# A routed feed-forward stage with 23 sorted tiles per half, zero rows written between row loads, and results stored from ScalarE's queue

## The chip, the cores and the metric

The kernel runs on one core of one Trainium2 chip. The metric is the device time of one execution in microseconds (us). "Before" was executed three times without a profile and once with it.

## The reference

A residual stream x of 4 x 512 tokens, 256 wide, passes six stages: feed-forward 0, attention 0, feed-forward 0 again, feed-forward 1, attention 1, feed-forward 1 again. Only the feed-forward stages are touched by the change. Each has a shared part and 8 experts, of which a token uses two:

```python
xf = layernorm(x)                                  # 2048 tokens x 256
scores = sigmoid(xf @ gate_w.T)                    # layer 1: softmax
topk_w, topk_idx = top_k(scores, 2)                # weights normalised over the two
h = silu(xf @ wg[e].T) * (xf @ wu[e].T)            # wg, wu: 176 x 256 for each expert e
all_out[e] = h @ wd[e].T                           # 256 wide
routed = sum of the two chosen all_out[e][token], each by its weight
x = x + 0.5 * (shared(xf) + routed)
```

## The kernel before

`ffn_phase` runs one feed-forward stage; it is called four times, as f0, f2, f3 and f5 (the name of its semaphores). The tokens are 16 blocks of 128, in B = 4 chunks of four blocks, and in two halves of HB = 8 blocks. Each engine has its own program, written out by hand; the only links between engines are semaphores.

**Sorting.** For each chunk, TensorE computes the router's logits, VectorE chooses the two experts (`choose`), weighs them (`weigh`) and works out the rows (`address`, which sets `idx_made`), and GpSimd scatters the normalised rows into a DRAM buffer `sorted_x` of the half (`scatter`, 8 indirect DMAs a chunk). Each expert has a region there. The last tile of an expert is filled up with zero rows: `pad(h)` on SyncE's queue (SP) reads 8 row numbers from `pad_row` and issues 8 DMAs of 128 rows each. `make_table` on VectorE counts, for a half, how many tiles of 128 rows each expert has, and writes the table `tab` of tile owners and first rows. After `address_results` the places of the results are known too.

**The tile loop.** A half has MTILES = 24 tiles, worked on as PAIRS = 12 pairs; i counts the pairs of both halves, 0 to 23. For a pair the work goes from SP (`load_rows`: two table reads and two DMAs) to TensorE (`turn_rows`, line 501, transposes into `misc`), ScalarE (line 675, copy to the high part), VectorE (line 922, low part), TensorE (`expand`, lines 68 to 70, into `pair_b`), ScalarE (line 681, silu), VectorE (line 927, product), TensorE (`turn_hidden`, line 525, into `bank`), ScalarE (line 687), VectorE (line 932), TensorE (`contract`, into `pair_a`), ScalarE (line 693, copy to `ysb`, which sets `y_kept`; the trace calls this buffer `f_hid`) and at last to `store_results` on SP, which writes the pair to `sorted_y` and sets `y_stored`. The engines are staggered: in its step i TensorE issues `turn_rows(i + 1)`, `expand(i)`, `turn_hidden(i - 1)`, `contract(i - 2)`. ScalarE's step i is `xt_hi` of pair i, silu of i - 1, the copy of `bank` for i - 2, and the copy to `ysb` for i - 3. VectorE's step i is `xt_lo` of i, the product of i - 1, the low part of i - 2, and then extra work: the routing of the last chunk in steps 2 to 7, and from step 15 on `combine` of one block of the first half, which waits for rows that GpSimd's `gather(0)` brings back from `sorted_y`.

**Who waits for whom around the change.** `gather(0)` waits until all 12 stores of the first half have landed. SP issues `store_results(i - 6)` behind `load_rows(i)`. Between the halves SP issues `pad(1)` and then waits (`rows_ready(1)`) for the pads, the table and the scatters, before `load_rows(12)`:

```python
for i in range(PAIRS):
    load_rows(i)
    if i >= 6:
        store_results(i - 6)
pad(1)
rows_ready(1)
for i in range(PAIRS, 2 * PAIRS):
    load_rows(i)
    store_results(i - 6)
```

After the loop the last chunk's shared part runs: its first silu (line 635) writes a buffer that shares memory with `ysb` and so waits for all stores.

Of the kernel before, what the change touches and what calls it, by code (L numbers as in the profile page):

```python
# [16 lines left out]
P = 128  # L17
D = 256
# [19 lines left out]
MTILES = 24  # L38
PAIRS = MTILES // 2
# [22 lines left out]
T_CUM, T_STEP, T_TILE, T_ROW, T_BASE = 0, 64, 72, 96, 120  # L62
T_COLS = 128
# [111 lines left out]
def ffn_phase(nc, sh, name, layer, dram, out, first, last):  # L175
# [6 lines left out]
    with ExitStack() as ctx:  # L182
# [145 lines left out]

        with nc.Block() as block:
            @block.sync  # L330
            def _(sp):
                def load_rows(i):
# [3 lines left out]
                    for j in range(2):  # L336
# [4 lines left out]
                def store_results(i):  # L341
                    h, m = i // PAIRS, 2 * (i % PAIRS)
                    sp.wait_ge(y_kept, i + 1)
                    sp.dma_start(sh.sorted_y[h][m * P:(m + 2) * P].rearrange("(j p) d -> p j d", p=P),
                                 ysb[:, i % 2]).then_inc(y_stored[i % 2], 16)
# [35 lines left out]
                for i in range(2 * PAIRS - 6, 2 * PAIRS):  # L381
                    store_results(i)
# [38 lines left out]
            def _(pe):  # L421
# [72 lines left out]
                def turn_rows(i):  # L494
                    pe.wait_ge(xrow_loaded[i % XROWS], 32 * (i // XROWS + 1))
                    if i >= 1:
                        pe.wait_ge(xlo_made, i)
                    for j in range(2):
# [6 lines left out]
                def expand(i, owners):  # L505
# [3 lines left out]
                    for j in range(2):  # L509
# [8 lines left out]
                def turn_hidden(i):  # L518
# [3 lines left out]
                    for j in range(2):  # L522
# [6 lines left out]
                def contract(i, owners):  # L529
# [3 lines left out]
                    for j in range(2):  # L533
# [33 lines left out]
                for i in range(2 * PAIRS):  # L567
                    h, m = i // PAIRS, 2 * (i % PAIRS)
                    if i == PAIRS:
                        pe.wait_ge(tab_made, 2)  # L570
                    owners.append([pe.value_load(tab[0:1, h, 0, m + j:m + j + 1], min_val=0, max_val=E - 1)
                                   for j in range(2)])
# [13 lines left out]
                    if i == 4:  # L586
# [18 lines left out]
            def _(act):  # L605
# [64 lines left out]
                for i in range(2 * PAIRS + 3):  # L670
                    if i < 2 * PAIRS:
                        act.wait_ge(xt_made, i + 1)
                        if i >= 2:
                            act.wait_ge(g_made, i - 1)
                        act.activation(xt_hi[:, i % 2], sh.misc[:], ACT.Copy).then_inc(xhi_made, 1)  # L675
                    m = i - 1
                    if 0 <= m < 2 * PAIRS:
# [1107 lines left out]
```

## Time and profile before

| | |
|---|---|
| median of three executions | 1722.87 us (1718.9 to 1726.45) |
| profiled execution | 1719.89 us |
| its span, first to last instruction | 1718.1 us |
| mean granted TensorE clock | 0.906 of full speed |
| TensorE / VectorE / ScalarE / GpSimd busy | 83% / 59% / 45% / 21% |

The span lies 1.8 us below the execution's own time. The four tile loops begin at 107, 678, 940 and 1562 us, each some 110 us long. A timeline gives for each instruction (or run of equal ones) its start, its length, its engine, its line and operation, and in brackets how long the engine had been idle and what released it. SPq is SyncE's queue.

### The profile page before, as it was taken

Reading aid. Unit: us, or ns where it says so; the run is one execution under the profiler, and the core shown is the slowest. Engines: PE = TensorE matmul, PEld = TensorE weight load, DVE = VectorE, ACT = ScalarE, POOL = GpSimd, SP = SyncE. Lnnn points to the kernel's source line nnn. Section 1 sums busy time; section 2 is a strip of 40 time slices with the busy share of each in tenths; the row PEclk is TensorE's granted clock in tenths of the full one; section 3 lists DMA queues with packets and bytes.
Section 4 is the critical chain, followed back from the end, with each engine's and each line's share of the span. In section 5 each row is a group of like instructions: output and inputs, shape, how many; then the busy total and the mean of one; then the engine's idle time right before and its main releaser. Section 6 shows DMA issues by size and latency. Waiting matters only on the chain. (4 is left out here: it accounts for less than half of the span.)

```text
span 1718.1 us, 27379 instructions
## 1 busy us (share of the span) xinstructions
PE 1427.3 (83%) x8396; PEld 1030.9 (60%) x8396; DVE 1011.0 (59%) x2620; ACT 766.4 (45%) x1439; POOL 353.6 (21%) x328
## 2 busy tenths in 40 slices
PE   4689956999999866998688998779899888789897
PEld 2479944444444455997566988533434333678896
DVE  5765545656554176655676645477667652775454
ACT  3444432545454443544443544226565664444442
POOL 0411342210110023133221132220110100221133
PEclk9899986889998888999799999769999997899999
DMA  5425426505220133452331452355132201332443
GB/s 179 142 90 158 148 88 113 75 7 75 37 41 2 55 115 108 142 175 83 118 131 56 136 176 89 78 60 75 27 50 39 38 2 47 122 98 83 151 148 117
DMA packets 107417, 157.75 MB, mean 92 GB/s; under 512 B 17232, under 2 KB 77920, under 8 KB 107280
## 3 DMA queue, kind: packets, MB, share of 16 engines
q1 hardware_dynamic: 93008, 121.90, 28.2%
q0 software_dynamic: 14272, 34.10, 6.2%
q8 instruction: 77, 1.26, 0.3%
q14 instruction: 60, 0.49, 0.1%
HBM read 75.59 MB, written 54.53 MB: 76 GB/s over the span
## 5 line engine op out<-in xcount | busy, mean ns | idle before, releaser
L1446 ACT ACTIVATE a_probs<-pair_b 128x512 f32<-128x512 f32 (+3 forms) x512 | 234.3, 514 | 170.2 <-PE pair_b L1276 98.8
L398 POOL DMA_INDIRECT sorted_x<-rows,f_idx x128 | 131.9, 1030 | 453.3 <-DVE f_idx L778 419.2
L1269 PE MATMUL pair_b<-a_q_stack,a_k_stack 64*128 64x512 f32 (+3 forms) x512 | 191.6, 450 | 22.7 <-DMA a_q_stack<-a_max_lo 12.7
L410 POOL DMA_INDIRECT f_arena<-sorted_y,f_y_idx x128 | 123.0, 961 | 299.3 <-issue 174.1
L1256 PE MATMUL pair_a<-a_k_stack,a_q_stack 62*128 62x512 f32 (+3 forms) x334 | 148.1, 475 | 17.7 <-DVEq L1518 12.1
L68 PE MATMUL pair_a<-f_ws_hi,f_hid_hi 128*128 128x256 f32 x288 | 93.0, 323 | 65.4 <-DVE x L845 24.8
L1199 POOL TENSOR_TENSOR a_context<-a_heads,a_rden 128x512 f32<-128x512 f32 x32 | 40.8, 1276 | 501.3 <-ACT a_rden L1460 501.3
L68 PE MATMUL pair_b<-f_wr_hi,f_xt_hi 128*128 x384 | 135.8, 354 | 0.0
L1290 PE MATMUL bank<-a_probs,a_v_one 128*32 128x512 f32 (+3 forms) x1024 | 127.9, 575 | 5.3 <-ACT a_heads L1453 5.3
L641 ACT ACTIVATE f_hid_hi<-f_hid 128x512 fp32r<-128x512 f32 x72 | 45.5, 631 | 186.5 <-DVE f_hid L827 186.5
L70 PE MATMUL pair_b<-f_wr_hi,f_xt_lo 128*128 x384 | 127.4, 332 | 0.0
L69 PE MATMUL pair_b<-f_wr_lo,f_xt_hi 128*128 x384 | 127.1, 331 | 0.0
L1531 DVE TENSOR_REDUCE a_neg_max<-pair_a 128x1 f32<-128x512 f32 x170 | 110.1, 678 | 27.5 <-PE pair_a L1256 26.3
L68 PE MATMUL pair_b<-x_hi,f_ws_hi 128*128 128x512 f32 x288 | 121.7, 423 | 2.0 <-DVE f_ws_lo L865 2.0
L1269 PEld LDWEIGHTS pair_b<-a_q_stack,a_k_stack 64*128 64x128 f32 x512 | 84.1, 196 | 64.9 <-ACT a_probs L1446 40.5
L1256 PEld LDWEIGHTS pair_a<-a_k_stack,a_q_stack 62*128 62x128 f32 x334 | 63.9, 202 | 94.7 <-issue 37.0
L68 PE MATMUL pair_a<-f_wr_hi,f_hid_hi 88*128 x384 | 116.6, 304 | 4.3 <-ACT f_hid L693 4.3
L69 PE MATMUL pair_b<-x_lo,f_ws_hi 128*128 128x512 f32 x288 | 116.9, 406 | 0.0
L70 PE MATMUL pair_b<-x_hi,f_ws_lo 128*128 128x512 f32 x288 | 115.7, 402 | 0.0
L70 PE MATMUL pair_a<-f_wr_hi,f_hid_lo 88*128 x384 | 108.2, 282 | 0.0
L69 PE MATMUL pair_a<-f_wr_lo,f_hid_hi 88*128 x384 | 107.9, 281 | 0.0
L922 DVE TENSOR_TENSOR f_xt_lo<-misc,f_xt_hi 128x512 fp32r<-128x512 f32 x96 | 66.2, 689 | 66.1 <-ACT f_xt_hi L675 65.6
(248 smaller groups left out, 3452.4 us busy)
## 6 DMA issues: line engine op xcount, KB each, us to landing
f_arena<-sorted_x SPq DMA_DIRECT2D x192, 128.0 KB, 2.1
sorted_y<-f_hid SPq DMA_DIRECT2D x96, 256.0 KB, 2.1
f_arena<-in_routed SPq DMA_DIRECT2D x32, 608.0 KB, 3.9
sorted_x<-zero SPq DMA_DIRECT2D x64, 128.0 KB, 1.7
a_q_stack<-a_qk_hi SPq DMA_DIRECT2D x64, 128.0 KB, 4.2
a_k_stack<-a_qk_hi SPq DMA_DIRECT2D x64, 128.0 KB, 4.6
f_arena<-in_shared SPq DMA_DIRECT2D x18, 384.0 KB, 3.9
a_q_stack<-a_qk_lo SPq DMA_DIRECT2D x32, 128.0 KB, 5.1
```

The costliest lines, as they stand in the source:

```text
L68: pe.matmul(out, w_hi, x_hi, start=start, stop=False, skip_group_check=skip)
L69: pe.matmul(out, w_hi, x_lo, start=False, stop=False, skip_group_check=skip)
L70: return pe.matmul(out, w_lo, x_hi, start=False, stop=stop, skip_group_check=skip)
L398: pool.indirect_dma_start(out=sh.sorted_x[k // HB], out_offset=bass.IndirectOffsetOnAxis(ap=idx[:, s, k:k + 1], axis=0), in_=sh.rows[:, c ...
L410: pool.indirect_dma_start(out=got[:, k % GOT, s], out_offset=None, in_=sh.sorted_y[h], in_offset=bass.IndirectOffsetOnAxis(ap=y_idx[:, s, ...
L641: act.activation(hid_hi[:, k % 2], hid[:, k % 2], ACT.Copy).then_inc(hid_hi_made, 1)
L922: dve.tensor_tensor(xt_lo[:, i % 2], sh.misc[:], xt_hi[:, i % 2].bitcast(F32), ALU.subtract).then_inc(xlo_made, 1)
L1256: pe.matmul(out[:, 0:end], stack[0][rows, b % 2, 2 * g + pair, q * P:(q + 1) * P], stack[1][rows, b % 2, 2 * g + pair, 0:end], start=True, ...
L1269: ins = pe.matmul(ps_scores[n % RING][:, lo:S], stack[1][rows, b % 2, 2 * g + pair, k * P:(k + 1) * P], stack[0][rows, b % 2, 2 * g + pair ...
L1290: ins = pe.matmul(ps_o[32 * j:32 * (j + 1), lo:S], v_one[:, b % 2, k, HG * g + j], probs[:, (2 * k + j % 2) % PROBS, j // 2, lo:S], start= ...
L1446: act.activation(probs[:, u % PROBS, half, lo:S], ps_scores[n % RING][:, lo:S], ACT.Exp, scale=float(HD) ** -0.5).then_inc(b_taken, 1)
L1531: dve.tensor_reduce(out, got, AX.X, ALU.max, negate=True).then_inc(a_taken, 1)
```

## The change

1. MTILES becomes 2 * HB + E - 1 = 23, PAIRS stays 12. The last pair of each half has one tile: `tiles(i)` gives 1 there, and transposes, matmuls, copies, the load and the store of that pair are half as large. The block of zeros beyond the regions, written at the start, has 7 tiles and not 8 per half.
2. `pad(1)` is cut into four pieces of two DMAs, each behind `load_rows(i)` for i = 7 to 10. `pad(0)` stays whole.
3. `store_results(i - 4)` is issued by ScalarE in its step i, behind the silu of pair i - 1 and ahead of the copy of `bank`. SP stores nothing.
4. The routing of the last chunk: `rank_rows` on TensorE in step 3, not 4; `weigh` and `address` on VectorE in step 4, not 5; `make_table` in 5, not 6; `address_results` in 6, not 7. `choose` stays in step 3.

```diff
-MTILES = 24
-PAIRS = MTILES // 2
+MTILES = 2 * HB + E - 1
+PAIRS = (MTILES + 1) // 2
...
+        def tiles(i):
+
+            return 1 if i % PAIRS == PAIRS - 1 else 2
...
-                    for j in range(2):
+                    for j in range(tiles(i)):
                         r = sp.value_load(tab[0:1, h, 1, m + j:m + j + 1], min_val=0, max_val=SORTED_ROWS - P)
...
-                def pad(h):
+                def pad(h, first_one, n):
 
                     sp.wait_ge(pad_made, h + 1)
-                    for e in range(E):
+                    for e in range(first_one, first_one + n):
...
-                pad(0)
+                pad(0, 0, E)
                 sp.wait_ge(w_split, SPLITS)
                 rows_ready(0)
-                for i in range(PAIRS):
+                for i in range(2 * PAIRS):
+                    if i == PAIRS:
+                        rows_ready(1)
                     load_rows(i)
-                    if i >= 6:
-                        store_results(i - 6)
-                pad(1)
-                rows_ready(1)
-                for i in range(PAIRS, 2 * PAIRS):
-                    load_rows(i)
-                    store_results(i - 6)
-                for i in range(2 * PAIRS - 6, 2 * PAIRS):
-                    store_results(i)
+                    if PAIRS - 5 <= i < PAIRS - 1:
+                        pad(1, 2 * (i - PAIRS + 5), 2)
...
-                    if i == 4:
+                    if i == 3:
                         rank_rows(B - 1)
...
+                def store_results(i):
+                    h, m = i // PAIRS, 2 * (i % PAIRS)
+                    act.wait_ge(y_kept, i + 1)
+                    act.dma_start(sh.sorted_y[h][m * P:(m + tiles(i)) * P].rearrange("(j p) d -> p j d", p=P),
+                                  ysb[:, i % 2, 0:tiles(i)]).then_inc(y_stored[i % 2], 16)
...
+                    if i >= 4:
+                        store_results(i - 4)
...
-                    if i == 5:
+                    if i == 4:
                         weigh(B - 1)
                         address(B - 1)
+                    if i == 5:
+                        make_table(1)
                     if i == 6:
-                        make_table(1)
-                    if i == 7:
                         address_results(1)
```

SP's queue between the halves, before. L337 and L338 are a row load (table read, DMA), L344 is a store, L351 and L352 are one zero write; eight of these stand in a row, two are shown.

```order
L344 DMA sorted_y<-f_hid 128x2x256 [waits f0_y_kept]
L351 TENSOR_LOAD f_pad_row [waits f0_pad_made]
L351 ISA x2
L352 ISA
L352 DMA sorted_x<-zero 128x256
...
L351 ISA x2
L352 ISA
L352 DMA sorted_x<-zero 128x256
L337 TENSOR_LOAD f_tab [waits f0_scattered1,f0_scattered0,f0_xt_made,f0_tab_made,f0_padded1]
```

The same queue in the changed kernel (there the row load is L344 and L345, the zero write L352 and L353), at the last of the four pieces:

```order
L344 TENSOR_LOAD f_tab
L344 ISA x2
L345 ISA
L345 DMA f_arena<-sorted_x 128x256
L352 TENSOR_LOAD f_pad_row [waits f0_pad_made]
...
L353 DMA sorted_x<-zero 128x256
L344 TENSOR_LOAD f_tab [waits f0_xt_made]
L344 ISA x2
L345 ISA
L345 DMA f_arena<-sorted_x 128x256
L344 TENSOR_LOAD f_tab [waits f0_scattered1,f0_scattered0,f0_xt_made,f0_tab_made,f0_padded1]
```

Only the single load of pair 11 now stands between the last zero write and the wait of the second half.

ScalarE before, from the copy to `ysb` (L693) of pair 11, the end of its step 14, to the end of step 15:

```order
L693 ACTIVATE f_hid<-pair_a 128x512 [waits f0_y_stored1,f0_d_made]
L675 ACTIVATE f_xt_hi<-misc 128x512 [waits f0_g_made,f0_xt_made]
L681 ACTIVATE f_act_s<-pair_b 128x352 [waits f0_ht_made,f0_g_made]
L687 ACTIVATE f_hid_hi<-bank 88x512 [waits f0_d_made,f0_ht_made]
L693 ACTIVATE f_hid<-pair_a 128x512 [waits f0_y_stored0,f0_d_made]
```

The same in the changed kernel (the copy to `ysb` is L702 there, the store L669):

```order
L702 ACTIVATE f_hid<-pair_a 128x256 [waits f0_y_stored1,f0_d_made]
L678 ACTIVATE f_xt_hi<-misc 128x512 [waits f0_g_made,f0_xt_made]
L685 ACTIVATE f_act_s<-pair_b 128x352 [waits f0_ht_made,f0_g_made]
L669 DMA sorted_y<-f_hid 128x256 [waits f0_y_kept]
L695 ACTIVATE f_hid_hi<-bank 88x512 [waits f0_d_made,f0_ht_made]
L702 ACTIVATE f_hid<-pair_a 128x512 [waits f0_y_stored0,f0_d_made]
```

The store of pair 11, now a single tile, stands behind a copy and a silu of later pairs; before, SP issued it, behind nothing but its own row loads.

## Rows read from the trace of the kernel before

**Rows 1.** Windows: stretch, length, busy PE, PEld, DVE, ACT, POOL; clock, DMA share, GB/s.

```profile
151.18:164.89 13.71, 10.24 (x66) 9.94 (x65) 3.81 (x7) 4.23 (x8) 0.00 (x0) 0.88 0.46 141
721.31:734.27 12.96, 10.27 (x66) 9.85 (x65) 3.88 (x7) 4.26 (x8) 0.00 (x0) 0.87 0.42 130
985.35:998.03 12.68, 10.27 (x66) 9.98 (x65) 3.81 (x7) 4.23 (x8) 0.00 (x0) 0.87 0.47 153
1606.68:1622.12 15.44, 10.93 (x66) 10.55 (x65) 3.82 (x7) 4.26 (x8) 0.00 (x0) 0.78 0.43 137
177.62:189.48 11.86, 8.66 (x66) 8.41 (x65) 5.28 (x11) 4.34 (x8) 8.99 (x10) 1.00 0.62 182
747.03:759.58 12.55, 9.99 (x66) 9.74 (x65) 5.33 (x11) 4.35 (x8) 9.53 (x10) 0.86 0.65 188
1010.77:1021.07 10.30, 8.67 (x67) 8.41 (x66) 5.29 (x12) 4.34 (x8) 7.86 (x9) 1.00 0.69 207
1634.88:1646.55 11.67, 10.22 (x66) 9.97 (x65) 5.28 (x11) 4.34 (x8) 8.93 (x10) 0.85 0.66 200
1650.79:1659.27 8.48, 8.48 (x67) 8.40 (x66) 5.55 (x11) 4.24 (x8) 2.75 (x3) 1.00 0.63 192
```

**Rows 2.** Timeline of SP's queue in f5: between the halves, then one store.

```profile
1600.19 8.25 SPq L352 DMA_DIRECT2D sorted_x<-zero  x8
1612.38 1.48 SPq L338 DMA_DIRECT2D f_arena<-sorted_x  x2
...
1615.10 1.44 SPq L338 DMA_DIRECT2D f_arena<-sorted_x  x2
...
1631.46 0.38 SPq L344 DMA_DIRECT2D sorted_y<-f_hid  x1
```

**Rows 3.** Timeline of ScalarE in f5: around the last store of half one; the first silu afterwards.

```profile
1630.84 0.60 ACT L693 ACTIVATE f_hid<-pair_a 128x512 f32<-128x512 f32 x1 [0.84 <-PE pair_a L70]
...
1633.21 0.47 ACT L681 ACTIVATE f_act_s<-pair_b 128x352 f32<-128x352 f32 x1 [1.29 <-PE pair_b L70]
...
1684.01 0.60 ACT L635 ACTIVATE f_hid<-pair_b 128x512 f32<-128x512 f32 x1 [2.29 <-DMA sorted_y<-f_hid]
```

**Rows 4.** Timeline of GpSimd in f5: the first gather of half one.

```profile
1634.36 0.99 POOL L410 DMA_INDIRECT f_arena<-sorted_y,f_y_idx  x1 [36.81 <-issue]
```

**Rows 5.** Timeline of VectorE in f5: its last low part (L932) and first combine (L856).

```profile
1634.28 0.69 DVE L932 TENSOR_TENSOR f_hid_lo<-bank,f_hid_hi 88x512 fp32r<-88x512 f32 x1
1638.97 1.01 DVE L856 SCALAR_TENSOR_TENSOR x<-f_arena,f_wts,x 128x256 f32<-128x256 f32 x2 [4.01 <-DMA f_arena<-sorted_y,f_y_idx]
1639.90 0.68 DVE L922 TENSOR_TENSOR f_xt_lo<-misc,f_xt_hi 128x512 fp32r<-128x512 f32 x1
```

**Rows 6.** Timeline of TensorE in f5: transposes before and behind the first combine.

```profile
1637.26 0.60 PE L525 MATMUL bank<-identity,f_act_s 128*88 128x128 f32 x4
...
1640.73 0.91 PE L501 MATMUL misc<-identity,f_arena 128*128 128x128 f32 x4 [1.45 <-DVE f_xt_lo L922]
```

**Rows 7.** The page, part 6: DMA issues, KB each, median us from issue to landing.

```profile
f_arena<-sorted_x SPq DMA_DIRECT2D x192, 128.0 KB, 2.1
sorted_y<-f_hid SPq DMA_DIRECT2D x96, 256.0 KB, 2.1
...
sorted_x<-zero SPq DMA_DIRECT2D x64, 128.0 KB, 1.7
```

**Rows 8.** Waits of SP's queue, 0 to 20 us: total, times, longest.

```profile
SPq L152 <- DMA sorted_x<-zero: 6.5, 1, 6.5
```

**Rows 9.** Windows on VectorE's routing work in f5, columns as in rows 1.

```profile
1577.37:1580.18 2.81, 2.65 (x21) 2.40 (x20) 2.57 (x10) 1.49 (x4) 0.00 (x0) 1.00 0.42 140
1585.29:1588.26 2.97, 2.97 (x29) 2.93 (x27) 2.56 (x17) 1.41 (x3) 0.61 (x1) 1.00 0.28 95
1589.90:1592.95 3.05, 3.05 (x24) 3.01 (x23) 2.74 (x15) 1.74 (x4) 2.16 (x3) 1.00 0.60 201
1594.58:1596.37 1.79, 1.79 (x13) 1.75 (x13) 1.58 (x10) 0.67 (x2) 1.40 (x2) 1.00 0.59 215
```

More of the change, by code:

```diff
@@ L327, in width, with rows_loaded @@
             return WC if n < T else WR
+        def tiles(i):
+            return 1 if i % PAIRS == PAIRS - 1 else 2
+        def rows_loaded(i):
+            return 16 * sum(tiles(at) for at in range(i % XROWS, i + 1, XROWS))
         with nc.Block() as block:
@@ L494, in turn_rows @@
                 def turn_rows(i):
-                    pe.wait_ge(xrow_loaded[i % XROWS], 32 * (i // XROWS + 1))
+                    pe.wait_ge(xrow_loaded[i % XROWS], rows_loaded(i))
                     if i >= 1:
                         pe.wait_ge(xlo_made, i)
-                    for j in range(2):
+                    for j in range(tiles(i)):
                         for kt in range(KT):
@@ L508, in expand @@
                         pe.wait_ge(h_made, i - 1)
-                    for j in range(2):
+                    for j in range(tiles(i)):
                         for kt in range(KT):
@@ L521, in turn_hidden @@
                         pe.wait_ge(hlo_made, i)
-                    for j in range(2):
+                    for j in range(tiles(i)):
                         for half in range(2):
@@ L532, in contract @@
                         pe.wait_ge(y_kept, i)
-                    for j in range(2):
+                    for j in range(tiles(i)):
                         for half in range(2):
@@ L571, in _ @@
                     owners.append([pe.value_load(tab[0:1, h, 0, m + j:m + j + 1], min_val=0, max_val=E - 1)
-                                   for j in range(2)])
+                                   for j in range(tiles(i))])
                     if i + 1 < 2 * PAIRS:
@@ L668, in _ @@
                         split = weights_by(k)
-                for i in range(2 * PAIRS + 3):
+                def store_results(i):
[3 more added lines that the diff above has]
+                                  ysb[:, i % 2, 0:tiles(i)]).then_inc(y_stored[i % 2], 16)
+                for i in range(2 * PAIRS + 4):
                     if i < 2 * PAIRS:
+                        n = tiles(i) * KT * P
                         act.wait_ge(xt_made, i + 1)
@@ L686, in _ @@
                             act.wait_ge(d_made, m - 1)
-                        act.activation(ht_hi[0:HALF, m % 2], sh.bank[0:HALF], ACT.Copy).then_inc(hhi_made, 1)
+                        act.activation(ht_hi[0:HALF, m % 2, 0:n], sh.bank[0:HALF, 0:n], ACT.Copy).then_inc(hhi_made, 1)
                     m = i - 3
                     if 0 <= m < 2 * PAIRS:
+                        n = tiles(m)
                         act.wait_ge(d_made, m + 1)
@@ L920, in _ @@
                     if i < 2 * PAIRS:
+                        n = tiles(i) * KT * P
                         dve.wait_ge(xhi_made, i + 1)
-                        dve.tensor_tensor(xt_lo[:, i % 2], sh.misc[:], xt_hi[:, i % 2].bitcast(F32),
+                        dve.tensor_tensor(xt_lo[:, i % 2, 0:n], sh.misc[:, 0:n], xt_hi[:, i % 2, 0:n].bitcast(F32),
                                           ALU.subtract).then_inc(xlo_made, 1)
@@ L930, in _ @@
                     if 0 <= m < 2 * PAIRS:
+                        n = tiles(m) * 2 * P
                         dve.wait_ge(hhi_made, m + 1)
[L932 to L933 removed]
+                        dve.tensor_tensor(ht_lo[0:HALF, m % 2, 0:n], sh.bank[0:HALF, 0:n],
+                                          ht_hi[0:HALF, m % 2, 0:n].bitcast(F32), ALU.subtract).then_inc(hlo_made, 1)
                     if i == 0:
```

23 lines of the change are left out of this document (10 added, 13 removed).

## The prediction, made before the changed kernel was run

> **What bounds the kernel now.** I read first the windows of busy time, then the timelines of the engines in the last tile loop (f5), where one sees who waits. In an undisturbed stretch of a tile loop TensorE is never idle: two pairs take 8.48 us, all of it busy at the full clock, 2.4 GHz (the last of [rows 1]). So a pair costs 4.24 us and a tile 2.12 us, and TensorE is the bound there. ScalarE is busy for 4.24 of the 8.48 us, VectorE for 5.55 with two combines.
>
> Each of the four loops departs from that at two places. The windows in [rows 1] run from one group of transposes (`turn_rows`) to the next but one, so that each would be 8.48 us long without a stop. The first four rows lie between the halves: 13.71, 12.96, 12.68 and 15.44 us, together 54.79, which is 20.9 more than 4 x 8.48. The next four lie about the first `combine`: 11.86, 12.55, 10.30 and 11.67, together 46.38, which is 12.5 more. Length less busy PE is the idle part. The rest is mostly clock: in six of the eight the mean granted clock is 0.78 to 0.88, since part of the stretch behind the idle time ran at half speed, 1.2 GHz; in two it is 1.00.
>
> Who is waited for between the halves stands in the queue of SP: the eight zero writes run from 1600.19 for 8.25 us, and the row load behind them starts only at 1612.38 [rows 2]. That is 8.25 us of issuing, the landing of the last write, and the table reads of the load. About the first combine it is a chain through five engines: ScalarE's copy of pair 11 ends at 1631.44 [rows 3], SP stores it at 1631.46 [rows 2], GpSimd's first gather starts at 1634.36 [rows 4], VectorE stands idle 4.01 us and combines at 1638.97, its `xt_lo` follows at 1639.90 [rows 5], and only then can TensorE go on, at 1640.73 [rows 6].
>
> **The change part by part.**
>
> One tile less per half: 8 tiles in four loops, 8 x 2.12 = 17.0 us of TensorE's time, on the path. Does a pair of one tile pass at its price? Its own `expand` is shorter, but in its step TensorE still has `turn_hidden` and `contract` of the earlier, full pairs, so the step lasts 4.24 - 1.0 us, and the copies through ScalarE and VectorE (0.60 and 0.69 us for a full pair [rows 3, 5]) fit in. I take it whole: **-17.0 us**. Behind the loop, ScalarE's last copy is half as wide (0.60 for 512 columns, 0.47 for 352 [rows 3], so about 0.4 for 256) and the store it feeds is 128 KB and not 256: writes of these sizes land in 1.7 and 2.1 us [rows 7]. The first silu waits for exactly this, 2.29 us [rows 3]. 4 x (0.2 + 0.4) = **-2.4 us**. The zeros written at the start shrink by an eighth; everything waits for them, SP alone 6.5 us [rows 8]: 6.5 / 8 = **-0.8 us**.
>
> Zero writes between row loads: the stop between the halves, 20.9 us, goes if the pieces fit elsewhere. A write takes SP 8.25 / 8 = 1.03 us and a pair of loads with a store takes 15.10 - 12.38 = 2.72 us from start to start, of which the store is some 0.4 [rows 2], so 2.3 without it. With two zero writes SP needs 2.3 + 2.1 = 4.4 us in a step of 4.24, for four steps. SP runs ahead of TensorE, though: three buffers of rows. The pieces begin when `make_table` has set `pad_made`; by my reckoning below that is 1.3 us into TensorE's step 5, the load for pair 8 then goes out some 3.3 and 4.4 us later and lands 2.1 us after that [rows 7], 1 to 1.5 us before TensorE wants it, and 0.15 us of this is lost in each of the next three steps. Then the load of pair 11 is a single one, and the last zero write has landed before `load_rows(12)` could go at all. What is late next would be the scatters of the last chunk, but they start a step earlier too, and eight at the 0.99 us of an indirect DMA [rows 4] and the gaps between them end well before the last zero write. So **-20.9 us**, with the clock lost there. The cover is about 1 us; if it is gone, each of four loads per loop is late (a rival below).
>
> Routing a step up: VectorE's extra work came as `choose` in step 3, nothing in 4, then 2.97 us (`weigh` and `address`) in 5, 3.05 (`make_table`) in 6 and 1.79 (`address_results`) in 7; `choose` is 2.81 [rows 9]. Now it stands in steps 3, 4, 5 and 6 in a row. A step's own work on VectorE is 1.8 us: 5.55 in two steps (the last of [rows 1]) less two pairs of combines at 1.01 [rows 5], halved. Four steps hold 7.1 + 2.8 + 3.0 + 3.05 + 1.8 = 17.7 us against 4 x 4.24 = 17.0. Followed row by row this makes `xt_lo` of pair 6 late by 0.5 us in layer 1 and 0.75 in layer 0, whose `weigh` has one operation more; afterwards it catches up. Bounds: 0 and twice that. **+2.5 us**. `rank_rows` waits in step 3 for `choose`, but TensorE stood there anyway for the `xt_lo` behind `choose`: nothing.
>
> Stores from ScalarE. The issue itself: none on ScalarE is in the trace. On SP it is 0.38 us [rows 2], on GpSimd an indirect one 0.99 [rows 4]; ScalarE is idle for half of each step, and behind the store only the copy of `bank` waits. That copy's successor on VectorE ends at 1634.97 [rows 5], and TensorE's next `turn_hidden` that needs it starts at 1637.26 [rows 6]: 2.3 us of cover. So nothing, taking SP's value. But the **place** counts. SP issued the store of pair 11 as soon as the copy was done, at 1631.46. ScalarE now issues it in its next step, behind the silu, which starts at 1633.21 and lasts 0.47 [rows 3]: at 1633.68, so 2.2 us later on TensorE's scale. The half-size store gives 0.4 back. GpSimd's gather, the first combine and TensorE's next transposes are all late by 1.8 us, for none of them has cover: VectorE already idles there in all four loops. 4 x 1.8 = **+7.3 us**.
>
> The longer idle time has a second price. In [rows 1] length less 8.48 less the idle part is 1.8 to 2.5 us in the four windows between the halves (idle 2.4 to 4.5), 1.5 and 1.7 in two of the combine windows (idle 2.56 and 1.45), and 0.2 in the other two (idle 3.20 and 1.63), where the clock stayed at 1.00. With idle parts of 3.3 to 5 us I take 1.8 in all four: 7.2 less the 3.6 paid now, **+3.6 us** (bounds 0 and 3.6).
>
> A rule to weigh against that: the Trainium skill, in "TensorE: Matmul & The Clock Gate", section "Part 1: The HAM clock gate (the "warmup" mystery)", says that an idle array falls to half clock and that the loss varies from run to run. The trace agrees: 3.20 us idle cost nothing while 1.45 us cost 1.7. Taken as it came so far, in six of eight stops, this term would be 1.8 us and not 3.6. And the same skill, in "DMA: Bandwidth & Descriptors", section "Issuing engines are not separate DMA queues", says that a DMA from another engine saves only the issuing sequencer's time. By that rule alone the move of the stores would cost nothing and the time would be that of the first rival, 1681.3 us; no row here shows ScalarE issuing.
>
> **Sum.** -17.0 - 2.4 - 0.8 - 20.9 + 2.5 + 7.3 + 3.6 = -27.7 us, against the profiled execution's own 1719.9 us: **1692.2 us**. That execution is 3 us below the median of the three others, inside their spread.
>
> **The rivals.**
>
> The gather is no later. The store's place in ScalarE's queue costs nothing, because the shorter pair 11 lets it go as early as before. For it: a 128 KB store and a copy of 256 columns, both lighter. Against: the gather starts 2.90 us behind SP's store [rows 2, 4], a landing and a reaction. The time would be 1692.2 - 10.9 = 1681.3 us.
>
> A single-tile pair saves only half its price, because its short step runs into the copies' latency. For it: the last pair of each half ends in a chain with no other pair behind it. Against: between the halves the neighbours are full. 1692.2 + 8.5 = 1700.7 us.
>
> Row loads come late in steps 8 to 11, since SP needs 4.4 us of each 4.24. For it: the margin is 1 us and the scatters of the last chunk run at the same time. Against: the median landing is 2.1 us [rows 7]. At 1 us per loop and a clock loss of 1.8 it gives 4 x 2.8 = 11 us: about 1703 us. The same holds if the second half still waits, for the scatters say: that part of the change would then not do what it says.
>
> Slower than before: ScalarE is held by each store for longer than its cover. Place: 96 stores, ahead of the copy of `bank`. The cover is 2.3 us; each us beyond it costs 96 us, and the 27.7 us are used up at 2.6 us per issue. At 3 us it would be 1692.2 + 96 x 0.7 = 1759 us. For it: nothing near; the nearest rows are 0.38 and 0.99.
>
> **How the numbers follow.** Forecast 0.53; gather no later 0.17; single pairs at half value 0.11; late row loads 0.12; ScalarE held 0.03; 0.04 for what I have not seen, half of it near no change. Faster by over 0.5% (8.6 us, about what a measurement of this kernel can tell from no change) are the first four and a little of the last: 0.94. Within: 0.03. Slower: 0.03. The range takes in the gather rival below and the late loads above: 1680 to 1704 us.
>
> **What would show it.** Between the halves, windows from transposes to transposes near 8.5 us less a tile, with no wait for rows. About the first combine, VectorE idle for 5.9 us in f5 instead of 4.01, with the store of pair 11 issued right behind a silu, and a half-speed stretch behind it in all four loops. `xt_lo` of pair 6 late by 0.5 to 0.8 us. The forecast is wrong if TensorE waits for row loads in steps 8 to 12, or if ScalarE's stores show up ahead of a late `bank` copy.

## The result and the profile after

The changed kernel takes 1712.10 us, median of twelve executions (1706.79 to 1716.61), against 1723.18 us for the kernel before, measured beside it. The ratio is 0.9923, with a 95% interval of 0.9900 to 0.9947: faster by 0.8%. The prediction was 1692.2 us with a range of 1680 to 1704, so the sign was right and the time lies outside the range. The profiled span is 1705.0 us where it was 1718.1: 13.1 us gained, 27.7 forecast.

The page after: TensorE's own work shrank as it should, from 1427.3 to 1410.9 us, and its mean clock fell from 0.906 to 0.900. Part 6 of the page (DMA issues, KB each, median us to landing) and SP's waits:

```profile
f_arena<-sorted_x SPq DMA_DIRECT2D x184, 128.0 KB, 2.1
sorted_y<-f_hid ACTq DMA_DIRECT2D x88, 256.0 KB, 2.4
...
sorted_x<-zero SPq DMA_DIRECT2D x64, 128.0 KB, 1.9
```

```profile
SPq L152 <- DMA sorted_x<-zero: 5.8, 1, 5.8
```

Against [rows 7] the row loads are fewer and as quick, stores and zero writes land 0.3 and 0.2 us later. Against [rows 8] the start is shorter by 0.7 us.

Windows of the changed kernel; columns as in [rows 1]. The first four run from the transposes of pair 8 to those of pair 11 (three steps, undisturbed 12.7), the next four from pair 11 to 13, the last four from pair 16 to 18:

```profile
138.63:152.93 14.30, 13.02 (x99) 12.57 (x98) 5.67 (x10) 6.66 (x12) 0.00 (x0) 1.00 0.52 166
709.28:722.99 13.71, 12.88 (x99) 12.56 (x98) 5.74 (x10) 6.55 (x12) 0.00 (x0) 1.00 0.53 168
969.97:983.59 13.62, 12.90 (x98) 12.57 (x97) 5.68 (x10) 6.54 (x12) 0.00 (x0) 1.00 0.53 169
1587.46:1601.66 14.20, 12.88 (x98) 12.56 (x97) 5.70 (x10) 6.55 (x12) 0.00 (x0) 1.00 0.56 176
152.93:160.80 7.87, 7.45 (x59) 7.20 (x57) 3.45 (x7) 4.32 (x9) 0.00 (x0) 1.00 0.61 182
722.99:730.79 7.80, 7.41 (x58) 7.16 (x57) 3.40 (x7) 4.29 (x9) 0.00 (x0) 1.00 0.64 197
983.59:991.46 7.87, 7.42 (x58) 7.16 (x57) 3.43 (x7) 4.35 (x9) 0.00 (x0) 1.00 0.65 198
1601.66:1609.36 7.70, 7.42 (x59) 7.17 (x57) 3.40 (x7) 4.18 (x9) 0.00 (x0) 1.00 0.59 174
...
172.57:188.29 15.72, 11.07 (x66) 10.70 (x65) 5.34 (x11) 4.40 (x8) 10.77 (x11) 0.78 0.54 153
742.57:758.37 15.80, 11.02 (x66) 10.66 (x65) 5.35 (x11) 4.40 (x8) 10.81 (x12) 0.78 0.53 152
1003.24:1018.33 15.09, 10.52 (x66) 10.27 (x65) 5.29 (x11) 4.40 (x8) 10.38 (x11) 0.77 0.53 155
1621.09:1635.69 14.60, 10.97 (x66) 10.61 (x65) 5.38 (x12) 4.40 (x8) 10.56 (x11) 0.77 0.52 160
```

Three readings. The stop between the halves is gone: 12.7 to 15.4 us in [rows 1] are 7.7 to 7.9, at full clock. The stop about the first combine has grown: 46.38 us became 61.21, and now the clock is 0.77 or 0.78 in all four loops. And a new one stands in steps 8 to 10, at 1.00 clock: 55.83 us against 50.88 before. That TensorE waits for row loads there is one of the signs by which the prediction was to be known as wrong.

The new one in f5, on SP's queue, with the TensorE row that waits for it:

```profile
1580.67 1.67 SPq L353 DMA_DIRECT2D sorted_x<-zero  x2
1583.39 1.67 SPq L345 DMA_DIRECT2D f_arena<-sorted_x  x2
1585.96 2.02 SPq L353 DMA_DIRECT2D sorted_x<-zero  x2
1588.78 1.48 SPq L345 DMA_DIRECT2D f_arena<-sorted_x  x2
1591.04 1.61 SPq L353 DMA_DIRECT2D sorted_x<-zero  x2
```

```profile
1593.17 0.66 PE L497 MATMUL misc<-identity,f_arena 128*128 128x128 f32 x4 [1.32 <-DMA f_arena<-sorted_x]
```

SP's step is 1588.78 - 1583.39 = 5.39 us where 4.4 was reckoned, and TensorE needs 4.24. TensorE waits once per loop, for pair 9 or 10: 1.28, 0.83, 0.72 and 1.32 us.

The chain to the first combine in f5, on ScalarE with its queue, GpSimd and VectorE (beside [rows 3 to 5]):

```profile
1617.09 0.38 ACT L702 ACTIVATE f_hid<-pair_a 128x256 f32<-128x256 f32 x1
...
1619.43 0.46 ACT L685 ACTIVATE f_act_s<-pair_b 128x352 f32<-128x352 f32 x1 [1.31 <-PE pair_b L70]
1619.44 0.35 ACTq L669 DMA_DIRECT2D sorted_y<-f_hid  x1
```

```profile
1622.01 0.99 POOL L406 DMA_INDIRECT f_arena<-sorted_y,f_y_idx  x1 [35.00 <-issue]
```

```profile
1627.35 1.01 DVE L865 SCALAR_TENSOR_TENSOR x<-f_arena,f_wts,x 128x256 f32<-128x256 f32 x2 [6.15 <-DMA f_arena<-sorted_y,f_y_idx]
1628.27 0.68 DVE L932 TENSOR_TENSOR f_xt_lo<-misc,f_xt_hi 128x512 fp32r<-128x512 f32 x1
```

The first row is ScalarE's copy of pair 11. It is over at 1617.47, but its store goes out at 1619.44, together with the next silu; between lie a copy and a wait of 1.31 us. VectorE then idles 6.15 us (5.9 forecast for f5, 4.01 before). In the other loops it idles 7.1 to 7.3 us.

Behind the loop, ScalarE of f5:

```profile
1668.20 0.39 ACT L702 ACTIVATE f_hid<-pair_a 128x256 f32<-128x256 f32 x1 [1.25 <-PE pair_a L70]
1668.62 0.34 ACTq L669 DMA_DIRECT2D sorted_y<-f_hid  x1
1670.44 0.60 ACT L631 ACTIVATE f_hid<-pair_b 128x512 f32<-128x512 f32 x1 [1.85 <-DMA sorted_y<-f_hid]
```

Here the half-size store landed sooner, 1.85 us of waiting against 2.29 in [rows 3]. In the other three loops the wait was 2.31, 2.72 and 2.40, against 2.22 before.

**Where the 13.1 us come from.** The sum over the four loops of each stretch, between transposes (t) of the pairs named, in us:

| stretch | before | after | forecast | measured |
|---|---|---|---|---|
| t3 to t8, routing | 89.64 | 91.91 | +2.5 | +2.3 |
| t8 to t11, row loads | 50.88 | 55.83 | 0 | +5.0 |
| t11 to t15, between the halves | 88.81 | 61.41 | -29.4 | -27.4 |
| t15 to t18, first combine | 63.35 | 78.10 | +10.9 | +14.8 |
| t23 to the last addition | 176.85 | 170.88 | -10.9 | -6.0 |
| all of the loop, with the rest | 591.97 | 580.10 | | -11.9 |

The other 1.2 us lie outside the loops. "Between the halves" holds 20.9 + 8.5 of the forecast, the last row 8.5 + 2.4.

### The profile page after: what moved, and what is told of

Read it like the earlier page. It is cut to its first block and busy times, and to the rows that moved or that the text cites. A ratio compares the mean times of both kernels' runs of the same rounds, so it can differ in the third digit from the quotient of the medians.

```text
span 1705.0 us, 26987 instructions
## 1 busy us (share of the span) xinstructions
PE 1410.9 (83%) x8268; PEld 1015.3 (60%) x8268; DVE 1004.3 (59%) x2620; ACT 763.4 (45%) x1439; POOL 355.0 (21%) x328
## 5 line engine op out<-in xcount | busy, mean ns | idle before, releaser
L1268 PE MATMUL pair_a<-a_k_stack,a_q_stack 62*128 62x512 f32 (+3 forms) x334 | 149.0, 477 | 17.6 <-DVEq L1530 11.9
L68 PE MATMUL pair_b<-f_wr_hi,f_xt_hi 128*128 x368 | 129.3, 351 | 0.0
L70 PE MATMUL pair_b<-f_wr_hi,f_xt_lo 128*128 x368 | 121.0, 329 | 0.0
L69 PE MATMUL pair_b<-f_wr_lo,f_xt_hi 128*128 x368 | 120.8, 328 | 0.0
L68 PE MATMUL pair_a<-f_wr_hi,f_hid_hi 88*128 x368 | 112.1, 305 | 5.0 <-ACT f_hid L702 5.0
L70 PE MATMUL pair_a<-f_wr_hi,f_hid_lo 88*128 x368 | 103.9, 282 | 0.0
L69 PE MATMUL pair_a<-f_wr_lo,f_hid_hi 88*128 x368 | 103.8, 282 | 0.0
L68 PEld LDWEIGHTS pair_a<-f_ws_hi,f_hid_hi 128*128 128x128 f32 x288 | 61.6, 214 | 70.7 <-issue 43.8
```

The source lines that it names most:

```text
L68: pe.matmul(out, w_hi, x_hi, start=start, stop=False, skip_group_check=skip)
L69: pe.matmul(out, w_hi, x_lo, start=False, stop=False, skip_group_check=skip)
L70: return pe.matmul(out, w_lo, x_hi, start=False, stop=stop, skip_group_check=skip)
L1268: pe.matmul(out[:, 0:end], stack[0][rows, b % 2, 2 * g + pair, q * P:(q + 1) * P], stack[1][rows, b % 2, 2 * g + pair, 0:end], start=True, ...
```

## Experiments

Each was timed against the kernel before on the same chip; ratios are given with their 95% intervals. Since the code outside the loops, nearly the same in all, differs by up to 8.5 us between two profiled executions, I compare kernels also by the loop sum, the last line of the table above, and by its stretches, four loops together. The loop sum has a spread of its own: its last part, behind t23, takes 168.6 to 173.7 us in the ten kernels with 23 tiles, and t11 to t15 differs by 3.2 us between the kernel before and `before_combine_two_later`, whose edit does not touch it. So a few us of loop sum decide nothing; the stretch that an edit touches does. The median of the kernel before was 1722.9 to 1725.2 us beside them. All start from the changed kernel unless said otherwise.

| kernel | median us | ratio | loop sum | t8-t11 | t11-t15 | t15-t18 |
|---|---|---|---|---|---|---|
| before | 1723 | 1 | 592.0 | 50.9 | 88.8 | 63.4 |
| changed | 1712.1 | 0.9923 | 580.1 | 55.8 | 61.4 | 78.1 |
| store_behind_copy | 1687.4 | 0.9782 | 562.2 | 54.1 | 60.5 | 57.5 |
| last_stores_on_sp | 1691.2 | 0.9804 | 559.8 | 55.4 | 61.1 | 55.9 |
| combine_two_later | 1681.2 | 0.9754 | 552.7 | 54.6 | 61.4 | 50.7 |
| zeros_whole | 1702.8 | 0.9897 | 575.0 | 50.7 | 62.2 | 78.2 |
| zeros_from_scalar | 1716.5 | 0.9964 | 587.5 | 50.7 | 74.3 | 75.7 |
| tiles_only | 1700.3 | 0.9882 | 568.6 | 50.7 | 78.5 | 57.4 |
| stores_only | 1727.0 | 1.0024 | 598.2 | 50.8 | 81.5 | 74.4 |
| split_with_sp_stores | 1699.4 | 0.9875 | 569.3 | 62.4 | 60.9 | 58.0 |
| split_and_stores_24_tiles | 1725.1 | 1.0017 | 593.7 | 57.0 | 68.0 | 75.4 |
| before_combine_two_later | 1709.1 | 0.9918 | 577.0 | 50.9 | 85.6 | 50.9 |
| best_version | 1674.9 | 0.9721 | 547.8 | 50.7 | 62.7 | 50.7 |
| best_routed_early | 1682.6 | 0.9769 | 549.9 | 50.7 | 66.2 | 50.7 |

**The place of the store.** In `store_behind_copy` ScalarE stores a pair right behind its own copy, in the same step:

```diff
-                    if i >= 4:
-                        store_results(i - 4)
...
                                        ACT.Copy).then_inc(y_kept, 1)
+                        store_results(m)
```

> The changed kernel, but ScalarE issues each pair's store right behind its own copy of that pair, in the same step, and not in the next step behind the silu. Theory (place in the queue): in the changed kernel the store of pair 11 goes out 2.6 us behind the transposes of pair 15, here 0.7 us behind them, so gather, first combine and TensorE's stop are 1.9 us earlier in each loop: VectorE idle 5.2 us instead of 6.2 to 7.3, TensorE's idle time before the transposes of pair 17 2.7 instead of 3.6 to 4.8, 7.6 us off the sum of the four loops, and up to 6 more if the half-speed stretches get shorter: 1699 to 1705 us against 1712. Rival (the store's place does not matter, the gather is slow for another reason, such as the new queue): the stop stays at 3.6 to 4.8 us and the time at 1712.

0.9782 [0.9724, 0.9839]. ScalarE in f5, and the four windows about the first combine:

```profile
1601.35 0.39 ACT L700 ACTIVATE f_hid<-pair_a 128x256 f32<-128x256 f32 x1
1601.76 0.34 ACTq L669 DMA_DIRECT2D sorted_y<-f_hid  x1
```

```profile
172.25:181.48 9.23, 8.64 (x66) 8.39 (x65) 5.37 (x11) 4.46 (x8) 6.95 (x8) 1.00 0.67 201
741.39:750.78 9.39, 8.62 (x66) 8.37 (x65) 5.41 (x11) 4.46 (x8) 7.09 (x8) 1.00 0.70 204
993.88:1003.29 9.41, 8.63 (x67) 8.38 (x66) 5.37 (x11) 4.46 (x8) 7.09 (x8) 1.00 0.68 201
1605.37:1617.92 12.55, 10.24 (x67) 9.99 (x65) 5.30 (x12) 4.46 (x8) 9.51 (x10) 0.86 0.59 174
```

The store leaves 0.6 us behind the transposes of pair 15 instead of 2.6, GpSimd's gather starts at 3.1 us (4.5 in f5) instead of 5.9 (5.1 in f5), and 20.6 of the 78.1 us go. So it is the place in the queue that costs. The stop shrank by more than expected: the store leaves 2.0 us earlier, the gather 2.8 and the first combine 4.0 in three loops (0.6 and 1.3 in f5), and why the last two differ from the first is not shown. Elsewhere 2.7 us are lost, so that the loop sum is lower by 17.9 us: t3 to t8 is 2.5 longer, nearly all of it one late row load in f2, the end of the loop takes 2.8 more, and some 2.6 come back in between. Moving two lines makes the gain nearly three times what it was.

In `last_stores_on_sp` only the last pair of each half is stored by SP again, the others stay where the change put them.

```diff
-                    if i >= 4:
+                    if i >= 4 and (i - 4) % PAIRS != PAIRS - 1:
                         store_results(i - 4)
...
+                    if i == PAIRS + 5:
+                        store_last(PAIRS - 1)
+                store_last(2 * PAIRS - 1)
```

> The changed kernel, but the store of the last pair of each half (pairs 11 and 23) is issued by SP, as before the change, the other 22 by ScalarE. Theory (place in the queue): SP has nothing ahead of it, the store of pair 11 goes out 0.7 us behind the transposes of pair 15, and the first combine is 1.9 us earlier, like with the store right behind the copy: 1699 to 1705. If the queue itself matters (stores from ScalarE landed in 2.4 us and not 2.1), this kernel is better than that one by up to 0.5 us per store, 4 us in all, half of it in the first silu behind each loop. Rival: no difference from the changed kernel.

0.9804 [0.9746, 0.9862]; 55.9 us where the store behind the copy gave 57.5. The two differ little, and the gather starts at 3.1 to 4.5 us with either. So only the last store of a half matters, and which engine issues it makes no difference that these runs can tell. That agrees with the Trainium skill, "DMA: Bandwidth & Descriptors", section "Issuing engines are not separate DMA queues", by which another engine spares the issuing sequencer's time and nothing else; what a queue's order in front of the DMA adds is the 2 us measured here.

**The combine's due time.** In `combine_two_later` the first combine stands in step 17.

```diff
-                    if PAIRS + 3 <= i < PAIRS + 3 + HB:
-                        combine(i - PAIRS - 3)
+                    if PAIRS + 5 <= i < PAIRS + 5 + HB:
+                        combine(i - PAIRS - 5)
```

> The changed kernel, but VectorE's eight combines of the first half start in step 17 and not in step 15. Theory (the stop about the first combine is nothing but VectorE's wait for the gathered rows, with TensorE at half speed behind it): the rows are there 11.5 us behind the transposes of pair 15, step 17 comes 12 us behind them, so the three steps from pair 15 to pair 18 take 12.7 us and not 18.8 to 20.0, and 25 to 27 us go: 1685 to 1688. Rival (the time is owed later: the combines of the first half now run into the end of the loop, where the last copies and the gather of the second half wait): at least half comes back behind the loop, 1698 or more.

0.9754 [0.9697, 0.9811]. Two of the four windows:

```profile
172.78:181.22 8.44, 8.44 (x67) 8.37 (x66) 3.75 (x7) 4.29 (x8) 5.38 (x6) 1.00 0.59 165
737.36:745.83 8.47, 8.47 (x66) 8.39 (x65) 3.79 (x7) 4.29 (x8) 5.33 (x6) 1.00 0.63 171
```

The whole stop is gone, 27.4 us, although the store is still late; and the stretch behind the last transposes is 0.9 + 0.2 us longer than in the changed kernel, so nearly nothing comes back there. The same edit on the kernel before:

> The kernel before with one edit: the combines of the first half start in step 17 and not in 15. Theory: the stop about the first combine, 12.5 us over four loops with its clock, is gone and nothing else changes: about 1722.9 - 12.5 = 1710.4, with 50.9 us for the transposes of pair 15 to those of pair 18 and not 63.35. The rows of the gather are there at 8.5 us behind the transposes of pair 15 in the early loops, so two steps are enough. Rival: the combines run one after the other behind the loop now, in front of the last chunk's addition, and what is saved comes back there (two combines of 2.0 us each in four loops: up to 8 to 16 us), so 1718 to 1724.

0.9918 [0.9888, 0.9949]: 50.91 us for that stretch, 12.4 less than before, and 0.6 us more behind the last transposes. With its 14 us this edit alone is worth as much as the whole change.

**The zero writes.** `zeros_whole` writes them in one piece again, ahead of pair 12.

```diff
                     if i == PAIRS:
+                        pad(1, 0, E)
                         rows_ready(1)
                     load_rows(i)
-                    if PAIRS - 5 <= i < PAIRS - 1:
-                        pad(1, 2 * (i - PAIRS + 5), 2)
```

> The changed kernel, but the eight zero writes of the second half stand in one piece again, behind the load of pair 11 and ahead of the wait of the second half; the stores stay on ScalarE. Theory (row loads of pairs 9 and 10 are late because zero writes fill SP's queue while the scatters run): TensorE's waits for row loads in steps 8 and 9, 0.7 to 1.3 us each, go, about 4.9 us with what follows them. And since SP no longer waits for copies, it can begin the eight writes some 2 us behind the transposes of pair 8, so the loads of pair 12 land about 16.2 us behind them, just ahead of the 16.8 us at which TensorE wants them: the stop between the halves does not come back, or by 1 to 2 us per loop. 1706 to 1712. Rival (the stop between the halves was taken away by the split of the zero writes): it comes back with about 5 us per loop, 1725 to 1730.

0.9897 [0.9865, 0.9929]. SP in f5, and the two windows of f5 from pair 8 and from pair 11:

```profile
1585.05 8.65 SPq L353 DMA_DIRECT2D sorted_x<-zero  x8
1595.84 9.82 SPq L345 DMA_DIRECT2D f_arena<-sorted_x  x9
```

```profile
1582.59:1595.23 12.64, 12.64 (x99) 12.53 (x98) 5.68 (x10) 6.44 (x12) 0.00 (x0) 1.00 0.52 177
...
1595.23:1603.96 8.73, 7.63 (x58) 7.18 (x57) 3.45 (x7) 4.04 (x8) 0.00 (x0) 1.00 0.50 155
```

No row load is late, and between the halves the four loops together are only 0.8 us above the changed kernel. The eight writes take SP 8.65 us as before (8.25 in [rows 2]), but they begin 1595.23 - 1585.05 = 10.2 us ahead of the transposes of pair 11; in the kernel before it was 1606.68 - 1600.19 = 6.5 [rows 1, 2]. SP no longer stands behind the store of pair 5, which waits for ScalarE. With 23 tiles, then, taking the stores off SP is enough to hide the zero writes; the split isn't needed for it.

`zeros_from_scalar` keeps the split but lets ScalarE issue the writes, two a step, in its steps 7 to 10, one ahead of the silu and one ahead of the copy to `ysb`; SP's four pieces are taken out:

```diff
+                    if 7 <= i < 11:
+                        zero_rows(2 * (i - 7))
...
+                    if 7 <= i < 11:
+                        zero_rows(2 * (i - 7) + 1)
```

> The changed kernel, but the eight zero writes of the second half are issued by ScalarE in its steps 7 to 10, two per step, one behind the copy of the transposed rows and one behind the copy of bank. Same bytes in the same steps, but SP has nothing in those steps except row loads. Theory, SP's time (two zero writes and a pair of loads take SP more than a step): TensorE no longer waits for row loads, and from the transposes of pair 8 to those of pair 11 the four loops take 50.7 to 51.2 us together, as where the zeros are written whole (50.67), not 55.83. Rival, traffic (zero writes landing beside row loads make the loads slower): still 54 us or more. The gather is as late as in the changed kernel, since the stores stay where they are: 78 us from the transposes of pair 15 to those of pair 18. Profiled span about 1700 by the first, 1705 by the second.

All eight writes of f5 were issued between 1590.01 and 1605.12 us, nearly all inside the stretch from pair 8 to 11, and that stretch still takes 50.70 us in four loops: it is SP's time that makes the loads late, not the traffic. The total is worse all the same, 0.9964 [0.9936, 0.9993], by a wait that I had not foreseen. ScalarE's queue in f5 with its last zero write, and SP's behind it:

```profile
1605.12 0.34 ACTq L673 DMA_DIRECT2D sorted_x<-zero  x1
```

```profile
1607.88 14.44 SPq L345 DMA_DIRECT2D f_arena<-sorted_x  x11
```

ScalarE reaches its step 10 only at the transposes of pair 11 (1605.60); SP, which runs ahead, then waits for the landing. The stop between the halves is back with 2 us of idle time and a clock of 0.85 per loop, 12.9 us in all.

**One part at a time.** `tiles_only` is the kernel before with 23 tiles (part 1); `stores_only` the kernel before with the stores on ScalarE (part 3); `split_with_sp_stores` leaves out part 3; `split_and_stores_24_tiles` leaves out part 1:

```diff
-MTILES = 2 * HB + E - 1
+MTILES = 24
...
-            return 1 if i % PAIRS == PAIRS - 1 else 2
+            return 2
```

> The changed kernel with 24 tiles and full last pairs again: parts 2, 3 and 4 of the change without part 1. By the stages of the other runs, each tile less was worth less than 2.12 us between the halves (6.4 us in four loops, not 8.5), 8.1 us between the last transposes and the last chunk's first silu, and some 6 us at the first combine, where the smaller store also let the gather go earlier: 20.5 us, against the 17.0 + 2.4 forecast for these. Theory: profiled span 1705.0 + 20.5 = 1725.5 us, near 1731 in the comparison, so slower than the kernel before by some 0.4%, with 67.8 us from the transposes of pair 11 to those of pair 15 (four undisturbed steps in four loops). Rival, each tile is worth its 2.12 us and no more: 1705.0 + 17.0 = 1722.0 us.

`tiles_only` and `stores_only` have the routing of before and the zeros whole; the edit of `zeros_whole` and the one below, with `store_results` on SP again, lead from the changed kernel to `tiles_only`, the second alone to `split_with_sp_stores`:

```diff
                     load_rows(i)
...
+                    if i >= 6:
+                        store_results(i - 6)
```

> The kernel before with the 23 tiles alone: stores on SP, zero writes in one piece, routing and combines as before. Theory: the two tiles per half pay 1.9 to 2.0 us each, four between the halves (the part of it behind pair 12, since the start of pair 12 hangs on SP's queue and not on TensorE) and four at the end of a loop, 15 to 16 us, and the start 0.6: 1723 - 16 = 1707, with the stop between the halves at its old 20 us and the one about the first combine at its old 12. Rival (a pair of one tile is worth half): 1715.

> The kernel before with the stores moved to ScalarE alone (behind the silu of the next step, as in the changed kernel): 24 tiles, zero writes in one piece, routing as before. Theory (it was the stores in SP's queue, which wait for copies, that held the zero writes back): the stop between the halves goes from 20.9 us to 0 to 2 in the sum of the four loops, the one about the first combine grows from 12.5 to 26 to 27: 1717 to 1720. Rival (the stop goes only when the zero writes are split): both stops stand, 1736.

> The changed kernel with the stores back on SP, behind the row loads as before the change; the zero writes stay split. Theory: SP now has 4.8 us of issuing in a step of 4.24, and its stores wait for copies, so rows are later in steps 8 to 11 than in the changed kernel (there 5 us in the sum of the loops): 8 to 15 us. The store of pair 11 goes out 0.8 us behind the transposes of pair 15 again, so the stop about the first combine falls from 27 to 7 to 12 us. Together 1698 to 1706. Rival (the place of the store is not what sets that stop): it stays at 27 us, 1715 or more.

`tiles_only`, 0.9882 [0.9819, 0.9946], has a loop sum 11.5 us below that of the full change: parts 2 to 4 together made it worse. The intervals of the two ratios overlap, but the stretches say where: parts 2 to 4 save 17.1 us between the halves and lose 2.6 on the routing, 5.1 on row loads and 20.7 about the first combine. With that store on SP the single tile itself helps there, 57.4 us against 63.4: the store leaves 0.6 us behind the transposes of pair 15 and not 0.8, and the gather follows at 3.1 us and not 3.7 in three loops. `stores_only`, 1.0024 [0.9997, 1.0051], is no gain: between the halves it saves 7.3 us where nearly all of 20.9 was expected (idle time of 1.6 to 2.6 us per loop stays), about the first combine it loses 11.1. With 24 tiles, then, the stores in SP's queue are only a part of that stop. `split_and_stores_24_tiles`, 1.0017 [0.9990, 1.0044], is 68.0 us between the halves, four undisturbed steps in four loops, and has late row loads too. Its profiled span is 1725.7 us against 1725.5 expected, but not by the steps I gave: in the loops 13.6 us of the expected 20.5 were found, and the stretch about the first combine is 2.7 us shorter with 24 tiles, not 6 longer: the store leaves 2.6 us behind the transposes of pair 15 with either size. The rest, 7.2 us, lies outside the loops and shows only how far two executions differ there.

`split_with_sp_stores`, 0.9875 [0.9818, 0.9932], separates the split from the stores. SP in f5:

```profile
1577.44 1.46 SPq L359 DMA_DIRECT2D sorted_x<-zero  x2
1578.95 0.45 SPq L351 DMA_DIRECT2D sorted_y<-f_hid  x1
1580.25 1.46 SPq L345 DMA_DIRECT2D f_arena<-sorted_x  x2
1582.48 1.47 SPq L359 DMA_DIRECT2D sorted_x<-zero  x2
```

With the store in it, SP's step is 1582.48 - 1577.44 = 5.0 us at its best, and three steps of TensorE take 15.6 us instead of 12.7 (62.4 over four loops), each of the three longer in every loop; the profile names a row load as what TensorE waited for in one loop only, and nothing in the others. Between the halves nothing is lost (60.9). Split and stores each remove that stop nearly by themselves once the last pair is a single tile; done both, the second buys nothing and its price stays.

**The best version.** 23 tiles, stores from ScalarE right behind their copy, zeros whole, combines from step 17, routing as before:

> 23 tiles, stores from ScalarE right behind their copies, zero writes of the second half in one piece behind the load of pair 11, routing in its old steps, combines from step 17. Theory: no stop between the halves and none about the first combine, no late row load in steps 8 to 11, the 2.3 us of the routing saved: 1681 (combines two steps later) less 4 less 2 less up to 1: 1672 to 1676. Rival (what was gained in one place is owed in another, the parts do not add): 1681 or more.

1674.92 us, 0.9721 [0.9666, 0.9776]. Its windows in f5 from pair 8, 11 and 16:

```profile
1564.93:1577.67 12.74, 12.74 (x98) 12.60 (x97) 7.76 (x20) 6.69 (x12) 2.88 (x3) 1.00 0.62 207
...
1577.67:1585.47 7.80, 7.57 (x59) 7.22 (x57) 3.31 (x7) 4.12 (x8) 0.00 (x0) 1.00 0.49 152
...
1597.26:1605.69 8.43, 8.43 (x66) 8.36 (x65) 3.77 (x7) 4.46 (x8) 6.25 (x7) 1.00 0.62 184
```

Each stop but 0.2 to 1.1 us between the halves is gone. With the routing one step up as well:

> The best version so far (23 tiles, stores right behind their copy on ScalarE, zeros written whole, combines from step 17, routing as before) with the routing of the last chunk one step up, as in the change. Theory: the early routing takes 2.3 to 2.9 us more in the transposes of pairs 3 to 8 (92 us and not 89.1 over four loops) and gives back the 0.2 to 1.1 us per loop that pair 12 still waits between the halves (61.4 us and not 62.7): together 1 to 1.5 us slower, 1674 profiled. Rival, the four waits of 0.2 to 1.1 us also cost clock: 2 us faster or more.

0.9769 [0.9723, 0.9815], loop sum 2.1 us longer. The routing cost its 2.8 us from t3 to t8, but the wait between the halves did not go (0.5, 1.4, 0.8 and 1.95 us), so the routing isn't what it waits for. The intervals of the last two overlap and 2.1 us of loop sum are within its spread, so only these stretches say that the step up isn't worth it.

The expected totals were often off where the stretches bore the theory out. `store_behind_copy`, `last_stores_on_sp`, `combine_two_later`, `zeros_whole` and `tiles_only` came out 3 to 12 us below what was expected, `stores_only`, `zeros_from_scalar` and `best_routed_early` 7 to 13 us above it.

## Why the prediction was wrong, point by point

- **Between the halves, -20.9**: the amount held, the clock included (windows at 1.00). That is luck in part, for the reason was not the one given: the pieces were reckoned to be needed, and `zeros_whole` shows that nearly all of it goes without them.
- **Row loads, 0 forecast, +5.0 measured.** This step failed. SP's step was reckoned as 2.1 us for two writes and 2.3 for the loads. The 1.03 us of a write, 8.25 / 8, was a misreading: [rows 2] give eight issues but only seven distances between them, and the last issue itself takes 0.33 us, so that a write comes every 1.13 us from start to start, and two writes with two loads need 4.5 us, more than TensorE's 4.24, when nothing else delays them. From start to start two writes took 2.3 to 2.8 us (1580.67 to 1583.39, 1585.96 to 1588.78) and two loads 2.3 to 2.6. What grew is mainly the read of a row number ahead of each write. In f5, before and then after (shortest, median and longest in ns, then the first and last start in us):

```profile
L351 SPq TENSOR_LOAD <-f_pad_row x8: 267/268/279, 1599.5 to 1607.4; - x8
```

```profile
L352 SPq TENSOR_LOAD <-f_pad_row x8: 264/397/490, 1579.7 to 1596.1; - x8
```

Steps of 5.39, 4.63 and 4.57 us used up the cover of "about 1 us"; why the reads took longer is open. The rival of late row loads was real at 5 of its 11 us; its clock loss was not.
- **Gather later and half clock, +10.9 forecast, +14.8 measured.** The mechanism was right and is shown by moving the store. Its size was off: idle time (length less busy PE) went from 8.8 to 17.6 us in four windows, 8.8 more and not 7.3. The clock term failed more: 9.7 us of half speed against 3.6 before, so +6.0 and not +3.6, since stops with 3.6 to 4.8 us of idle TensorE cost 2.0 to 2.6 us each, above the 1.8 taken. The Trainium skill's rule in "TensorE: Matmul & The Clock Gate", section "Part 1: The HAM clock gate (the "warmup" mystery)", that an idle array falls to half clock, agrees: four of four, while in `store_behind_copy` less than 0.8 us of it cost next to nothing in three loops and 2.3 us cost 1.8 in the fourth. How long the idle time is does not settle it, for before the change 3.20 us of it cost 0.2 [rows 1].
- **One tile less, -17.0, and end of loop, -2.4.** Between the halves a tile gave 1.5 to 1.7 us and not 2.12: 6.4 of 8.5. The short step is not fully used: TensorE stands 0.3 to 0.5 us before the transposes of pair 13, and the profile shows nothing that it waits for. Behind the last transposes the copy came 7.6 us earlier over four loops, but from its start to the silu only 0.5 us were gained, less than the 0.8 by which the copy itself is shorter: the smaller write landed sooner in one loop of four, and `tiles_only`, with that store on SP, has the same stretch (56.67 and 56.70 us). A further 2.1 us are lost between the first silu and the last addition; `tiles_only` loses 2.0 there too, and why stays open.
- **Start, -0.8 forecast.** SP's wait for the zeros is 0.7 us shorter. It held.
- **Routing, +2.5 forecast, +2.3 measured.** The amount was right by luck, its place was not. `xt_lo` of pair 6 was to be late, which would show at the transposes of pair 7; in the sum of four loops the step that ends with them is only 0.4 us longer. The cost stands where `rank_rows` went, taken as nothing: the steps from pair 4 to 5 are 2.7 us longer, and 0.7 come back in the next, which `rank_rows` left. TensorE in f0, the last matmul of `rank_rows` and the transposes of pair 5:

```profile
124.66 0.17 PE L450 MATMUL pair_a<-f_so_far,ones 128*128 128x8 bf16 x1
125.78 0.63 PE L497 MATMUL misc<-identity,f_arena 128*128 128x128 f32 x4 [0.95 <-DVE f_xt_lo L932]
```

The `xt_lo` named there was over at 124.79, so TensorE waited for something else. In its program the reads of the table for the next step stand between `rank_rows` and the transposes; that they are the cause is not shown.
- **ScalarE held by its stores**: no sign of it, an issue took 0.34 to 0.41 us and `bank`'s copy followed.

The four misses (row loads 5.0, first combine 3.9, end of the loop 4.9, between the halves 2.0) all have one sign and add up to 15.8 us; the sum was off by 14.6, since 1.2 us were gained in small amounts elsewhere. The range held one rival at a time; it did not allow for part of three at once.

## What to carry to other kernels

A DMA that others wait for belongs right behind the instruction that makes its data: which engine issued it mattered little here, its place in that engine's order costs all that stands ahead. When two edits each hide the same stop, measure each alone: the second gains nothing and keeps its own price. And where an engine waits for a chain that can't be made shorter, asking for its result two steps later (here 14 us of the kernel before, by changing one offset) may beat every shortening of the chain.

## What was not expected of the hardware

Eight zero writes in a row came every 1.13 us on SP; in pieces of two between row loads a write took 1.1 to 1.4 us in f5, and the read of its row number 0.26 to 0.49 us where it had been 0.27. The 128 KB store behind the loop left ScalarE waiting for 1.85 to 2.72 us, the 256 KB store of before for 2.22 to 2.29: the size of such a write says little of when it lands. And in three loops of four the gather started 2.5 us behind the store of pair 11 where that store left early, and 3.3 us behind it where it left 2 us later; why is open.
